# A transformer layer with two-expert routing: expert results added by scatter in one DRAM row per token, with weights split and rows zeroed during attention

## What was changed

- The expert and shared weights are split into parts by GpSimd during attention, in 27 pieces, and kept in `w_parts` in DRAM; the experts phase loads ready parts on SyncE, 12 transfers for an expert, each waiting for the one before.
- Means and deviations for the second normalisation are computed during attention, and half of the rows is loaded back before attention ends.
- The shared phase has 8 further steps of one tile each; routing goes in 8 groups of 4 steps instead of 5 groups. The plan of the blocks is made during the further steps.
- Each scattered row carries 4 more numbers: its token, its first place and two scores. In the experts phase ScalarE weighs a result by its score, and GpSimd adds it to the token's row of `y_rows` by an indirect transfer with an addition. GpSimd issues the loads of the blocks too. A scatter waits until the one before it has landed.
- `y_rows` has one row per token, zeroed during attention. The last phase reads it with plain loads of four tiles, has 24 tiles of the shared expert instead of 32, and applies scale and shift on ScalarE after the transpose.

```diff
 attention, SyncE
+                sp.dma_start(d.y_rows[GQ * G:GQ * G + GQ, :].rearrange("(t p) h -> p t h", p=P),
+                             zeros[:].unsqueeze(1).to_broadcast([P, 2, H])).then_inc(zero_out, 16)
+                if 0 <= G - 2 < PIECES:
+                    store_piece(G - 2)
+                if 0 <= G - 1 < PIECES:
+                    load_piece(G - 1)
...
+                    for b in d.first_half:
+                        d.load_rows(sp, b)
 attention, GpSimd
+            def split_piece(i):
+                pool.wait_ge(piece_in, 16 * i + 16)
+                pool.tensor_copy(piece_hi[:], piece_raw[:]).then_inc(piece_split, 1)
+                pool.wait_ge(piece_split, 2 * i + 1)
+                pool.tensor_tensor(piece_raw[:].bitcast(F32R), piece_raw[:], piece_hi[:].bitcast(F32),
+                                   ALU.subtract).then_inc(piece_split, 1)
 shared phase, VectorE
+            for n in range(ALL):
...
+                if n % GS == 0 and 0 < n <= STEPS:
+                    place(n // GS - 1)
+                if n % GS == GS - 1 and n < STEPS:
+                    choose(n // GS)
...
+                if n == STEPS + 2:
+                    plan_ends()
+                if n == STEPS + 3:
+                    plan_experts()
+                if n == STEPS + 4:
+                    plan_rows()
 experts phase
+            for e in range(1, E):
+                if e >= 2:
+                    end = sp.value_load(d.ends_i[0:1, e - 2:e - 1], min_val=1, max_val=NBLK)
+                    hold(sp, d, f.y_mm, end)
+                for k in range(PIECES):
...
+                    sp.wait_ge(d.w_ready, 16 * (PIECES * (e - 1) + k + 2))
...
+            def scatter(m, par):
+                if inside(m - 1, NBLK):
+                    hold(pool, d, y_sent[1 - par], 16 * half(m - 1, 1 - par) + 16)
+                hold(pool, d, f.y_out, m + 1)
+                pool.indirect_dma_start(d.y_rows, bass.IndirectOffsetOnAxis(ap=goes_to[:, par, :], axis=0),
+                                        y[:, par, :], None, compute_op=ALU.add).then_inc(y_sent[par], 16)
...
+            def step(n, par):
                 if inside(n + 2, NBLK):
-                    hold(sp, d, f.xT_mm, n + 1)
+                    pool.wait_ge(ride_done, n + 1)
+                    hold(pool, d, f.xT_mm, n + 1)
                     load(n + 2, par)
                 if inside(n - 2, NBLK):
-                    store(n - 2, par)
+                    scatter(n - 2, par)
...
-                act.activation(y[:, par, :], f.y_bank[par][:, 0:H], ACT.Copy).then_inc(f.y_out, 1)
+                act.activation(y[:, par, :], f.y_bank[par][:, 0:H], ACT.Copy, scale=score[:, par:par + 1]
+                               ).then_inc(f.y_out, 1)
 last phase
-                        pool.indirect_dma_start(
-                            y[:, g, i % DEPTH, :], None, d.y_rows,
-                            bass.IndirectOffsetOnAxis(ap=d.place_i[:, k, n:n + 1], axis=0)
-                        ).then_inc(y_in[g][i % DEPTH], 16)
+            def load(k):
+                q = order[k]
+                sp.dma_start(slot(k), y_v[:, C * q:C * q + C, :]).then_inc(y_in[k % RING], 16)
```

More of the change, by code:

```diff
@@ L282, in _ @@
                         output_weights(b)
+                if m >= NG + 2:
+                    split_piece(m - NG - 2)
+                for b in range(NB - 2):
+                    if m == NG * (b + 2) + 4:
+                        deviations(pool, d, b)
+            for i in range(ALL - NG - 2, PIECES):
+                split_piece(i)
+            deviations(pool, d, NB - 2)
         @block.scalar
@@ L737, in pe_turn_rows @@
             pe.wait_ge(f.xT_lo_done, m)
-        for c in range(streams * HC):
-            mm = pe.transpose(x_bank[:, P * c:P * c + P], rows[:, P * c:P * c + P], d.ident[:])
+        for c in range(f.columns_at(m)):
+            mm = pe.transpose(x_bank[:, P * c:P * c + P], rows(c), d.ident[:])
         mm.then_inc(f.xT_mm, 1)
@@ L832, in shared_phase @@
     STEPS = d.steps
-    CHUNK = TB // 2
+    ALL = STEPS + d.extra
+    GROUPS = len(d.groups)
+    GS = STEPS // GROUPS
+    RING = d.ring
+    NBLK = d.blocks
+    W = d.piece
+    ROW = d.row
     Z, rows = d.Z, d.mod_rows
@@ L869, in shared_phase @@
[L869 to L877, removed]
+        best1, code1, best2, code2, total, gap, place2 = (
+            sb(n, [P, GS, 2], F32) for n in ("best1", "code1", "best2", "code2", "total", "gap", "place2"))
@@ new lines, in shared_phase @@
+        base = sb("base", [P, GROUPS + 1, E], F32)
+        place_i = sb("place_i", [P, 2, NT], I32)
+        count = sb("count", [P, E], F32)
+        nblocks = sb("nblocks", [P, E], F32)
+        ends = sb("ends", [P, E], F32)
+        starts = sb("starts", [P, E + 1], F32)
+        moved = sb("moved", [P, E + 1], F32)
+        jump = sb("jump", [P, E], F32)
+        PLAN_GROUP = GROUPS - 2
+        behind = h_rows[PLAN_GROUP % RING][:, :, :, :].rearrange("p s t h -> p (s t h)")[:, 0:NBLK * E].rearrange(
+            "p (m e) -> p m e", e=E)
@@ L878, in shared_phase @@
+        over = behind[:, 0:d.most, :].rearrange("p m e -> p (m e)").rearrange("p (e m) -> p e m", e=E)
+        moved_by = sb("moved_by", [P, NBLK], F32)
+        expert_of = sb("expert_of", [1, NBLK + 2], F32)
+        packed = sb("packed", [1, 3, NBLK // 2], F32)
+        free_i = sb("free_i", [1, E], I32)
+        w_loaded = [sem(f"s_w_loaded{i}") for i in range(2)]
+        x_loaded = d.x_loaded
+        gate_loaded = sem("s_gate_loaded")
+        router_split = sem("s_router_split")
         offset_done = sem("s_offset_done")
-        norm_done, scaled_done, copied = sem("norm_done"), sem("scaled_done"), sem("copied")
+        norm_done, scaled_done = sem("norm_done"), sem("scaled_done")
@@ L882, in shared_phase @@
         route, rank_mm, placed = sem("route"), sem("rank_mm"), sem("placed")
-        sent = [sem(f"sent{g}") for g in range(len(d.groups) - 1)]
-        z_v = x1.rearrange("(b t p) h -> b p t h", p=P, t=TB)
+        sent = [sem(f"sent{i}") for i in range(RING)]
+        free_known, padded, plan = sem("free_known"), sem("padded"), sem("plan")
         block = ctx.enter_context(nc.Block())
-        CHOSEN = 13
-        SCORED = CHOSEN + 4
+        CHOSEN = 12
+        SCORED = CHOSEN + 6
         ROUTE = SCORED + 6
-        FEW = 4
@@ L891, in shared_phase @@
[L891 to L922, removed]
+        PLAN = 20 + E - 1
+        ONCE = 16 * 2 * 2 * GS
+        def streams(m):
+            return 2 if m < STEPS else 1
+        def both_halves(m, o):
+            b = m // TB
+            if m < STEPS:
+                return rows[:, b:b + NB // 2 + 1:NB // 2, o:o + H]
+            return rows[:, b:b + 1, o:o + H]
@@ L924, in _, with rows_at, turned_columns @@
+        def rows_at(m):
+            if m < STEPS:
+                return h_rows[m // GS % RING][:, :, m % GS, 0:H]
+            return scaled[:, m % 2, 0:1, :]
+        def turned_columns(m):
+            return lambda c: rows_at(m)[:, c // HC, P * (c % HC):P * (c % HC) + P]
+        weights = [columns_of(d.w_shared, 3 * W, W * k, n) for k, n in enumerate((I, I, H))]
         @block.sync
         def _(sp):
-            for half in range(2):
-                b = NB // 2 * half
-                sp.dma_start(Z[:, TB * b:TB * b + FEW, :], z_v[b, :, 0:FEW, :]).then_inc(x_first, 16)
@@ new lines, in _ @@
+            sp.dma_start(bias[:], router_bias.to_broadcast([P, E])).then_inc(w_loaded[1], 16)
+            sp.dma_start(rows[:, :, 0:H], d.mod_d.rearrange("o (b n) -> o b n", b=NB)[:, :, 3 * H:4 * H]
+                         .to_broadcast([P, NB, H])).then_inc(gate_loaded, 16)
+            for j in range(2):
+                for k in range(HC):
+                    src = d.mod_d.rearrange("o (b j c p) -> p (o j) c b", b=NB, j=4, c=HC)[:, j + 1, k, :]
+                    sp.dma_start(d.mod_cols[:, j, k, :], src, allow_slow_non_contiguous=True).then_inc(gate_loaded, 16)
@@ L950, in _ @@
-            for g, (first, size) in enumerate(d.groups[:-1]):
-                pool.wait_ge(sent[g], 64 * size)
+            d.set_tables(pool)
+            deviations(pool, d, NB - 1)
+            for g, (first, size) in enumerate(d.groups):
+                pool.wait_ge(f.rows_ready, first + size)
+                pool.wait_ge(placed, 2 * g + 2)
+                for i in range(size):
+                    for half in range(2):
+                        n = STEPS * half + first + i
+                        for k in range(2):
+                            pool.indirect_dma_start(
+                                d.x_rows, bass.IndirectOffsetOnAxis(ap=place_i[:, k, n:n + 1], axis=0),
+                                h_rows[g % RING][:, half, i, :], None).then_inc(sent[g % RING], 16)
@@ L1019, in _, with normalise @@
-            f.act_products_high(act, STEPS - 1, 1)
+            def normalise(m):
+                if m % TB == 0 and m < STEPS:
```

(177 more changed lines are left out.)

890 lines of the change are left out of this document (362 added, 528 removed).

## The program it belongs to

```python
# x: (4, 2048, 256) f32; 8 experts, top 2, I = 512
h = layernorm(x) * (1 + ca) + sa
x = x + ga * attention(h)                    # one head of 128, 2048 keys per batch, softmax
h = layernorm(x) * (1 + cb) + sb
shared = (silu(h @ shared_gate.T) * (h @ shared_up.T)) @ shared_down.T
probs = sigmoid(h @ router_w.T + routing_bias)
scores, indices = top_k(probs, 2);  scores = scores / sum(scores)
combined = sum over a token's two experts e of score_e * ((silu(h @ gate_w[e]) * (h @ up_w[e])) @ down_w[e])
return x + gb * (shared + combined)
```

## Baseline

| what | number |
|---|---|
| median of 3 runs | 1790.76 us (1788.8 to 1791.09) |
| profiled execution, its span | 1788.52 us, 1786.8 us |
| PE, DVE, ACT, POOL busy | 1645.2, 1046.3, 826.2, 497.9 us |
| attention: PE busy in 0 to 655 us | 619.37 us, its last matmuls in the window 620 to 630 us |
| shared phase: PE busy in 655 to 900 us | 202.69 us, last matmuls in the window 880 to 890 us |
| no matmul | windows 630 to 640 us and 890 to 930 us |
| one steady step of the shared phase, from its first gate matmul to the next step's (664.62 to 670.58 us) | 5.96 us |
| weights of experts 1 to 7 split from | 935.78, 1042.00, 1153.45, 1201.88, 1293.88, 1342.31, 1405.30 us |
| granted clock | 0.50 in the windows from 630 to 660 us and from 890 to 940 us, 1.00 in 960 to 1560 us |

### Profiler output for the unedited kernel

One profiled execution on the slowest core, in us unless ns is written; L12 is line 12 of the kernel. 1 busy time (PEld: TensorE's weight loads), 2 busy tenths in 40 slices (PEclk: granted clock), 3 DMA queues, 4 the chain that ended last, 5 costly groups with the idle time before them and its releaser, 6 DMA issues. The chain is left out here.

```text
span 1786.8 us, 34539 instructions
## 1 busy us (share of the span) xinstructions
PE 1645.2 (92%) x10888; PEld 1492.6 (84%) x10889; DVE 1046.3 (59%) x2242; ACT 826.2 (46%) x1628; POOL 497.9 (28%) x504
## 2 busy tenths in 40 slices
PE   8899999999999959897609999999999999988997
PEld 7899999999999848797508888888888888877886
DVE  6777777777778757576533333333333333338987
ACT  5566666565655545455203333333333333335553
POOL 4423223222000030654751020111022400007775
PEclk9999999999999969999859999999999999999999
DMA  3211111111011060211252121122122111114544
GB/s 113 95 43 42 42 42 45 40 47 37 25 37 36 25 230 7 89 73 60 104 192 99 53 88 56 53 91 88 54 90 90 53 53 56 53 43 122 159 144 139
DMA packets 102463, 134.34 MB, mean 75 GB/s; under 512 B 11620, under 2 KB 89572, under 8 KB 102252
## 3 DMA queue, kind: packets, MB, share of 16 engines
q1 hardware_dynamic: 85948, 86.56, 14.8%
q0 software_dynamic: 15312, 44.58, 7.5%
q10 hardware_dynamic: 1120, 2.10, 0.3%
HBM read 79.71 MB, written 53.49 MB: 75 GB/s over the span
## 5 line engine op out<-in xcount | busy, mean ns | idle before, releaser
L794 DVE TENSOR_TENSOR e_aT_lo<-e_bank,e_aT_hi 128x512 fp32r<-128x512 f32 x136 | 94.1, 692 | 239.2 <-ACT e_aT_hi L781 239.2
L757 PE MATMUL e_bank<-e_w_hi,e_xT_hi 128*128 x544 | 225.9, 415 | 0.0
L757 PE MATMUL e_bank<-e_w_hi,e_xT_lo 128*128 x544 | 214.0, 393 | 0.0
L757 PE MATMUL e_bank<-e_w_lo,e_xT_hi 128*128 x544 | 213.3, 392 | 0.0
L800 DVE TENSOR_TENSOR e_prod<-e_silu_g,e_bank 128x512 f32<-128x512 f32 x136 | 93.6, 688 | 189.9 <-PE e_bank L757 189.9
L1394 ACT ACTIVATE e_y<-e_bank 128x256 f32<-128x256 f32 x136 | 52.2, 384 | 320.8 <-PE e_bank L33 320.8
L1565 POOL DMA_INDIRECT y<-y_rows,place_i x128 | 131.7, 1029 | 218.1 <-POOLq L1253 179.4
L608 DVE TENSOR_REDUCE bmax<-s_pair 128x1 f32<-128x512 f32 (+1 forms) x192 | 166.1, 866 | 12.1 <-PE s_pair L33 9.1
L346 ACT ACTIVATE pT_hi<-t_pair 128x512 fp32r<-128x512 f32 (+1 forms) x192 | 136.0, 749 | 78.6 <-PE t_pair L470 76.8
L627 DVE TENSOR_TENSOR pT_lo<-t_pair,pT_hi 128x512 fp32r<-128x512 f32 (+1 forms) x192 | 160.1, 862 | 17.5 <-ACT pT_hi L346 15.5
L339 ACT ACTIVATE prob<-s_pair,negmax 128x1024 f32<-128x1024 f32 x128 | 141.7, 1116 | 57.1 <-DVE negmax L620 51.2
(11 more groups left out here) (294 smaller groups left out, 4562.9 us busy)
## 6 DMA issues: line engine op xcount, KB each, us to landing
e_h<-x_rows SPq DMA_DIRECT2D x136, 128.0 KB, 2.0
y_rows<-e_y SPq DMA_DIRECT2D x136, 128.0 KB, 1.7
XS<-in_x SPq DMA_DIRECT2D x32, 256.0 KB, 2.7
XR<-in_x SPq DMA_DIRECT2D x32, 256.0 KB, 2.6
x<-XR SPq DMA_DIRECT2D x32, 256.0 KB, 2.1
out<-Z SPq DMA_DIRECT2D x16, 512.0 KB
Z<-x SPq DMA_DIRECT2D x2, 2048.0 KB, 15.6
e_w_raw<-in_gate_w POOLq DMA_DIRECT2D x7, 512.0 KB, 4.2
```

The lines of the kernel that those rows point to most:

```text
L757: mm = pe.matmul(out[:, 0:I], l, w, start=(c == 0 and k == 0), stop=(c == HC - 1 and k == 2))
L794: dve.tensor_tensor(flat(aT_lo, par), a_bank[:, 0:I], flat(aT_hi, par).bitcast(F32), ALU.subtract).then_inc(f.aT_lo_done, 1)
```

## Expected

It took TensorE to bound attention and experts, GpSimd's gathers the last phase. Terms -41 - 14 - 59 + 39 + 5 + 3 + 3 = -64 us gave about 1727 us, between 1692 and 1785.

## Timing with the edit

New time over old: 0.9731, so faster.

The changed kernel takes 1740.86 us (median of 4 runs, 1739.59 to 1745.72), the kernel before 1789.84 us beside it; the ratio is 0.9731, 95% interval 0.971 to 0.9752. That is 49 us less; the forecast was 64 us less.

A forecast was written before the change was run, and what follows sets the result against it.

The forecast's parts named there:

- 10 us of the 50.8: Between shared phase and experts: plan, last scatters and padding leave TensorE's path; 10 us of wait stay, 41 us gained.
- The term that was mis-sized most: Experts phase: an adding scatter may take 4 us, hidden behind a 4.84 us block; small stalls and score work cost 3.
- two small stalls: Experts 3 and 5 last only about 48 us, 12 chained transfers barely fit; stalls with per-block score work cost 3 us.
- The other outcome that the forecast named: Experts: adding scatters 5.7 us issue to issue, GpSimd paces, 122 us more, kernel near 1850; slower by over 0.2%: 0.15.
- The second mis-sized term: Last phase: loses its gathers and 8 tiles, 131 us in place of about 190, a gain of 59 us.
- GpSimd's gathers set the pace before: Last phase before: bound by GpSimd, 128 gathers at 1.38 us take 177 us, against 155 us of TensorE work.
- The 8 tiles: Shared phase: 8 added steps at 4.84 us each cost 39 us.
- More routing groups and the plan: Shared phase: eight routing groups for five, and the plan beside the extra steps, add about 5 us of cost.
- The start of the shared phase: Statistics and weights made during attention cut the 16.5 us wait and the half clock behind it, gaining about 14 us.
- Attention was to cost 3 us: Attention phase: made denser by the added work, it costs 3 us more.

## Review

### Why the prediction was right in its direction and range, and 15 us too optimistic

**The main cause.** The kernel became 49 us faster because TensorE no longer stands still for 50.8 us between the shared phase and the experts; the wait is 5.0 us now. All other stages together changed by only -2.6 us (start of the shared phase -11.7, last phase with the gap ahead of it -44.5, shared phase +32.5, experts +20.3, attention +0.8). The forecast left 10 us of the 50.8 and so counted 41; 45.8 came.

With the 8 further steps of the shared phase taken out again this gap was 29.5 us and the kernel took 1762.1 us instead of 1740.9. So 24.5 us of the gap are hidden by work put beside the last 16 scatters and the plan. The other 21.3 us are there even without that work. By the traces they are almost all the earlier start of these scatters: 3.6 us ahead of TensorE's end, where the kernel before began them 18.9 us behind it. There GpSimd was 7.0 us late with the group ahead, and another 11.15 us passed to its next instruction, behind the meeting of all engines. One run tests this in part. With the further steps out and the last 16 scatters behind a meeting, they began 11.8 us behind TensorE's end, the gap was 38.9 us and the kernel took 1773.8 us. What delayed them in that run was VectorE, which worked on the plan until 1.0 us before. The last 11.9 us, from 38.9 to 50.8, were not rebuilt in a run. In the kernel before, the plan was not on the path: it ran on VectorE from 903.45 to 915.0 us, while the scatters lasted until 928.6 us.

**The term that was mis-sized most: the experts phase.** The forecast said that an adding scatter might land in 4 us and would hide behind a block of 4.84 us, and it charged the phase 3 us. It landed in 3.9 us, so that part was right. But what has to fit into a block is the step from the issue of one scatter to that of the next. That step was 4.77 us on average away from weight loads, so the chain had no reserve. Beside the loads of an expert's weights it was 5.33 us on average and up to 6.00, and the phase grew by 20.3 us, from 666.2 to 686.5.

Two runs show that the addition and the weight loads are both needed. With scatters that do not add, the phase was 670.1 us and the kernel took 1721.8 us. With adding scatters but no weight loads for experts 2 to 7 it was 668.4 us and 1723.3 us. Weights that come too late for two short experts, for which the forecast had allowed two small stalls, do not explain it: the run without the addition kept all weight loads, and 16.4 us of the 20.3 were gone. The other outcome that the forecast named was an adding scatter of 5.7 us from issue to issue that slows all 136 blocks, for 122 us. Steps that waited for the scatter before were that long only beside weight loads; away from them none was over 4.94 us.

The scatters must not overlap. The Trainium skill, DMA: Bandwidth & Descriptors, Rules for kernel authors, says that an accumulating transfer reads its destination and writes it later, that nothing holds the bytes in between, and that one should wait for the semaphore of the earlier one. No run here let two overlap; what the wait costs is in the trace, 236.9 us of GpSimd's time, 103 times. The same page of the Trainium skill, under Latency and other measured facts, gives the latency of an HBM access as 0.2 us on average and 2 us at high load. The step of 4.77 us that becomes 5.33 us beside the weight loads goes the same way, and so does the shorter phase when they are left out; which part of the path was loaded, no run here separates.

**The second mis-sized term: the last phase.** The forecast put it at about 190 us before and 131 us after, a gain of 59. With the gap ahead of it, it took 184.6 us before and 140.1 us after, a gain of 44.5. So 5.4 us of the miss stand in the figure for before. The other 9.1 us stand in what comes on top of the tiles: 24 tiles at 4.84 us are 116 us, and the forecast added 15 us for start, tail and small stalls, where 23.9 us came. 12.0 us of these are the gap, which was 4.3 us before. The last scatter had to wait for the landing of the one issued at 1596.89 us, went out at 1601.44 us, 3.1 us after the last matmul, and all engines met behind it. Without the addition that gap was still 9.3 us, so no run explains most of it. That GpSimd's gathers set the pace before was right, but the prize was small: with half of the gathers in the kernel before, the phase took 170.1 us instead of 180.3, and the kernel 1776.3 us. TensorE, and VectorE at 141.77 us busy in 150, stood close behind.

**What was right or too cautious.** The 8 tiles were counted as 39 us more in the shared phase; the run that moved them back measured 42.1 us there and 40.3 us in the last phase, so moving them is nearly neutral, and what counts is what runs beside them. More routing groups and the plan were to cost 5 us more. In fact TensorE's waits behind the routing chains came to 22.9 us in 12 short pieces (22.1 us in 7 before), and a wait of 4.8 us that the kernel before had ahead of its last group's places is gone. The start of the shared phase was to gain 14 us, with the half clock behind it; the gap alone gained 11.7. The shared phase itself gained 6.2 us beyond its 8 tiles at 4.84 us each; which part of it is the clock, no run separates. Attention was to cost 3 us and cost 0.8, although GpSimd was busy in it for 235.55 us instead of 134.22 and the DMA engines for 0.42 of the time instead of 0.15.

The total therefore came closer than its terms. Experts and last phase were too optimistic by 32 us together, and gap, shared phase and attention too cautious by 16 us. That these partly cancelled was luck.

### What to carry to other kernels

A gap between phases is a chain on whichever engine is last. In the kernel before it was GpSimd's scatters and not the plan, and the moment at which the scatters began set the length of the gap. Tiles that may stand in either of two phases cost about the same in both (42.1 and 40.3 us for eight) and hide such a chain for almost nothing. A serial chain of transfers, one per block, has to be measured from issue to issue and under the traffic that will run beside it, since a chain as long as the block has no reserve and turns every slow transfer into time. And where an engine's program order puts a wait for a transfer ahead of work that TensorE needs, a late transfer on a side path stops TensorE.

### What the runs showed of the hardware

- An indirect scatter of 128 rows of 1 KB took GpSimd 1592 ns with an addition and 999 ns without, and landed 3.9 and 2.4 us after its issue.
- The time around a meeting of all engines differed widely. With VectorE last, 1.0 us passed from its end to GpSimd's next instruction (876.14 to 877.11 us). With GpSimd's indirect transfers last, it was 4.8 and 7.6 us from the end of the last scatter to the next phase's first load, with the landing of that scatter in it (with and without the extra meeting), and 11.15 us at the end of the shared phase before, with no engine busy in them. No run here shows what the differences are made of.
- TensorE, held back by other engines, still looks 96% busy in a window of the page, because the profile models the ends of matmuls. The number of matmuls in the window, 111 against 127 without the weight loads, showed the loss.
- The clock still dropped behind the shorter gap. Ahead of the shared phase TensorE stood still for 4.8 us, and it was granted 0.50 (1.2 GHz) from 630 to 645 us and 0.88 in the five microseconds behind. Before, it stood still for 16.5 us and was granted 0.50 from 630 to 660 us. Counted from the first matmul of the phase, some 15 us were at half clock after (629.67 to 645) and some 19 us before (640.64 to 660), so the shorter gap gave back little of the slow stretch.
